# Splitting a VectorE subtraction into four instructions of 512 columns in a graph network kernel

**Profile.** The page is one execution under the profiler, slowest core; times in us unless marked ns, Lnnn a source line. Parts: engine busy times, 40 slices in busy tenths (PEclk is TensorE's granted clock), DMA queues, the critical chain, the costliest instruction groups (busy, mean ns, idle before and its releaser), DMA issues. The chain is left out here.

```text
span 4919.0 us, 113636 instructions
## 1 busy us (share of the span) xinstructions
PE 4577.5 (93%) x33989; PEld 4299.6 (87%) x33989; DVE 4041.2 (82%) x5039; ACT 3556.0 (72%) x6878; POOL 3590.7 (73%) x3396
## 2 busy tenths in 40 slices
PE   7999999999999999999999999999999999998256
PEld 6999999999999999999998999999999999998144
DVE  4888988888898888889888888888988888886335
ACT  3677777777777777777777777777777777777136
POOL 3777777777777777777777777777777777775370
PEclk9999999999999999999999999999999999998578
DMA  8999999999999999999999999999999999996220
GB/s 209 203 220 216 225 217 216 217 220 224 217 223 216 214 215 226 217 215 227 218 226 216 220 218 221 216 221 213 225 218 216 225 219 218 217 220 159 91 76 27
DMA packets 522147, 1010.60 MB, mean 205 GB/s; under 512 B 120832, under 2 KB 379072, under 8 KB 471800
## 3 DMA queue, kind: packets, MB, share of 16 engines
q1 hardware_dynamic: 403544, 758.08, 66.5%
q0 software_dynamic: 112960, 242.16, 21.7%
q10 hardware_dynamic: 5600, 9.83, 0.7%
HBM read 830.78 MB, written 186.16 MB: 207 GB/s over the span
## 5 line engine op out<-in xcount | busy, mean ns | idle before, releaser
L856 PE MATMUL psum<-chi,zhi 128*128 128x256 f32 x7840 | 2202.8, 288 | 0.0
L553 POOL DMA_INDIRECT gq<-qtab,idxs x1568 | 1794.8, 1145 | 477.8 <-issue 474.2
L859 PE MATMUL psum<-clo,zhi 128*128 128x256 f32 x7840 | 2124.8, 280 | 0.0
L548 POOL DMA_INDIRECT gx<-in_xg,idxs x1568 | 1542.1, 984 | 543.6 <-issue 477.3
L858 PE MATMUL psum<-chi,zlo 128*128 128x256 f32 x6272 | 1756.2, 280 | 0.0
L856 PEld LDWEIGHTS psum<-chi,zhi 128*128 128x128 f32 x7840 | 1478.5, 189 | 2.2 <-issue 2.2
L712 DVE TENSOR_TENSOR z<-psum,shb 128x1536 f32<-128x1536 f32 (+1 forms) x784 | 1132.2, 1485 | 418.6 <-PE psum L828 413.8
L859 PEld LDWEIGHTS psum<-clo,zhi 128*128 128x128 f32 x7840 | 1475.5, 188 | 0.0
L858 PEld LDWEIGHTS psum<-chi,zlo 128*128 128x128 f32 x6272 | 1183.1, 189 | 2.0 <-issue 2.0
L601 ACT ACTIVATE zhi<-z 128x1536 fp32r<-128x1536 f32 (+1 forms) x784 | 991.5, 1265 | 2.8 <-DVE z L712 2.2
L739 DVE TENSOR_TENSOR zlo<-z,zhi 128x1536 fp32r<-128x1536 f32 (+1 forms) x784 | 929.2, 1225 | 0.0
(11 more groups left out here) (212 smaller groups left out, 5671.8 us busy)
## 6 DMA issues: line engine op xcount, KB each, us to landing
shb<-shc SPq DMA_DIRECT2D x392, 640.0 KB
shb<-shc SPq DMA_DIRECT2D x392, 512.0 KB
rows<-ot SPq DMA_DIRECT2D x392, 416.0 KB
e<-in_eT SPq DMA_DIRECT2D x392, 128.0 KB
drow<-rankd SPq DMA_DIRECT2D x392, 128.0 KB
gx<-in_xg,idxs POOLq DMA_INDIRECT x1568
gq<-qtab,idxs POOLq DMA_INDIRECT x1568
qtab<-qs ACTq DMA_DIRECT2D x25, 256.0 KB, 5.6
```

The costliest lines, as they stand in the source:

```text
L548: nc.gpsimd.indirect_dma_start(out=gx[:, s, k, :], out_offset=None, in_=xg[:, :], in_offset=bass.IndirectOffsetOnAxis(ap=ids[:, k:k + 1], ...
L553: nc.gpsimd.indirect_dma_start(out=gq[:, s, k, :], out_offset=None, in_=qtab[:, :], in_offset=bass.IndirectOffsetOnAxis(ap=ids[:, TC + k:T ...
L856: mm(tpb[:, k, :], zhi[:, s, j, e], chi[:, j, :], start=(j == 0), stop=False)
L859: last = mm(tpb[:, k, :], zhi[:, s, j, e], clo[:, j, :], start=False, stop=(j == ST - 1))
```

**Timings so far.**

| what | before |
| --- | --- |
| time, median of 3 runs | 4926.42 us (4915.56 to 4927.47) |
| profiled execution, its own time | 4921.03 us |
| its span | 4919.0 us |
| TensorE matmul busy | 4577.5 us (93%) |
| VectorE busy | 4041.2 us (82%) |
| ScalarE busy | 3556.0 us (72%) |
| granted clock of TensorE, mean | 0.963 |
| subtraction L739, all 784 | 929.2 us |
| VectorE's idle time before `kq` (L757), whole span | 116.2 us |
| VectorE's idle time before `z` (L712), whole span | 418.6 us |

**Reference program.**

```python
acc = sh[:, 0:1] * (x_e @ C[:, 0, :])
for s in range(1, S):                      # S = 9
    acc = acc + sh[:, s:s + 1] * (x_e @ C[:, s, :])
return acc * w                             # once for keys, once for values
...
attn = jnp.einsum('ehd,ehd->eh', q[edge_src], k)
# softmax over the edges of a node, weighted sum, output projection, normalisation, a second layer
```

**Modification.** The subtraction that makes `zlo` for the four pairs of harmonics was one instruction over slices 0 to 2 (1536 columns) and one over slice 3 (512 columns). It becomes four instructions of 512 columns, each of which raises `zlo_done`. With the subtraction for the ninth harmonic, which is as before, a chunk now raises `zlo_done` five times (`ST` is 5), so the two waits on it count five for each chunk in place of three.

```diff
                             if c.old(1):
                                 dve.wait_ge(zhi_done, 2 * c.value())
-                                dve.wait_ge(zlo_done, 3 * c.value())
+                                dve.wait_ge(zlo_done, ST * c.value())
...
-                        rest(slice(0, 3))
+                        for j in range(3):
+                            rest(slice(j, j + 1))
                         dve.wait_ge(zhi_done, 2 * n)
-                        rest(slice(3, ST - 1))
+                        for j in range(3, ST - 1):
+                            rest(slice(j, j + 1))
...
                     def tensor_products(t):
                         s, n = t.slot(2), t.value() + 1
-                        pe.wait_ge(zlo_done, 3 * n)
+                        pe.wait_ge(zlo_done, ST * n)
```

**Forecast.** The prediction took TensorE to set the pace in the long stretch of chunks. VectorE's added 63 to 107 us would fit into its waits, with nothing taken off TensorE or ScalarE, so no change: 4926 us, range 4908 to 4946.

**Outcome.** Faster: a run takes 3.2% less time than it did.

The changed kernel takes 4762.49 us, median of 3 runs (4759.57 to 4766.66), against 4926.42 us before: a ratio of the means of 0.9675, 95% interval 0.9651 to 0.9698. It is 3.3% faster; no change was forecast.

A forecast was written before the change was run, and what follows sets the result against it.

The forecast's parts named there:

- additional time of VectorE: VectorE's three small subtractions replacing the long one: 63 to 107 us over 392 chunks, absorbed by waits before kq and next z.
- A faster end: Faster than forecast by over 0.3%, only through gathers that happen to fall better; chance 0.07.
- The strongest way to slower: In chunks without gather stall, late kq makes VectorE set the pace: 0.13 us per chunk, 51 us, 4977 us; slower: 0.15.

**Why the prediction was wrong.**

The main cause of the gain: in the kernel before, GpSimd, which issues eight gathers a chunk, set the pace, and the long subtraction, which reads both inputs from SBUF, held its gathers up. A gather that began under it took up to 2.5 us in place of 0.94, and the query gathers took 1145 ns in the mean, after the change 949 ns. That was shown without any splitting: with the subtraction left at 1536 columns and 1753 ns but one of its inputs read from PSUM in place of SBUF, the kernel took 4765.49 us, like the changed one with 4762.49 and unlike the kernel before with 4926.42. And with the four pieces kept, but the multiplication that makes z reading both inputs from SBUF, it took 5127.73 us.

- **"In the long stretch of chunks TensorE sets the pace."** Wrong, and this is the step that failed. TensorE was 98% busy there (489.92 of 500 us), close enough to look like the bound, but its largest wait, 112.6 us in 36 times for gathers, pointed to another engine. GpSimd's busy time and its issue time filled 2998.1 us of 3000. The prediction never weighs GpSimd, whose busy share was only 73%; the 0.30 us of issue ahead of each gather, which isn't counted as busy, fills the rest.
- **"VectorE gets 63 to 107 us of additional work. Nothing is taken off TensorE or ScalarE."** The first sentence was right: the subtractions rose from 929.2 to 993.4 us, by 64.2. The second left GpSimd out of the account, whose busy time fell by 3590.7 - 3317.0 = 273.7 us; TensorE's fell too, by 55.7 us.
- That the additional time of VectorE fits into its waits was right: its idle time before `kq`, the instruction behind the subtractions, fell from 116.2 to 48.1 us over the span, and TensorE had no wait for VectorE's subtractions.
- **"A faster end would only come from gathers that happen to fall better."** The gathers were the way, but not by chance. The page before had the sign: two kinds of gathers with the same amount of indices, 984 ns the one and 1145 ns the other, the second more often issued where the long subtraction stood.
- The strongest way to slower, VectorE as the pace, did not come: TensorE is busy in all of 500 us (2000 to 2500) after.

The gain ends where TensorE becomes the limit. GpSimd's need fell by about 0.7 us a chunk, from 11.3 to 10.6, a chunk's time only by 0.37, from 11.32 to 10.95. With pieces of 1024, 512 and 512 columns the kernel took 4778.44 us, though its gathers were held up by 0.64 us a chunk, against 0.22 in the changed one: most of the hold-up that four pieces still take away is no longer on the path.

The Trainium skill states in SBUF — State Buffer, "Who interferes with whom", that a VectorE instruction with two SBUF inputs contends with a GpSimd instruction that reads SBUF, and that one with at most one SBUF input, outside the 2-port performance modes, does not contend. This case agrees: the gathers take their row numbers from SBUF; under the multiplication with two SBUF inputs one took 2.53 us, under the same multiplication with one input in PSUM 0.94. The same section of the Trainium skill infers that a `tensor_tensor`, as the subtraction is one, leaves the issuing of DMAs alone; for these gathers the measurement decides, and they are held up.

What stays open: a held-up gather ends 0.82 us behind the end of the instruction it began under, and an undisturbed one takes 0.94 us in all, so the hold-up falls in its first 0.12 us. Whether that is its reading of the row numbers or another early step was not tried.

**What to carry to other kernels.**

Add an engine's issue gaps to its busy time before calling it idle: an engine that is 73% busy and waits for nobody can be the pace-setter, as it was here. Where GpSimd issues gathers, compare the spans of equal gathers; those that are longer may stand under something, and a long VectorE instruction with two SBUF inputs is the first to look for. Put one input into PSUM or cut the instruction into pieces, down to where another engine becomes the limit and no further: a gather waits for the one piece it began under, so the length of a piece is what counts.

**What the runs showed of the hardware.**

- A held-up gather ends a fixed time behind the instruction it began under: 0.82 us behind the long subtraction of 1.75 us, behind the first piece of 0.69 us and behind the multiplication of 1.76 us with two SBUF inputs. In all five traces, every gather that began under a TENSOR_TENSOR of VectorE with two SBUF inputs and took over 0.965 us (3743 of them) ended 0.81 to 0.84 us behind the end of the TENSOR_TENSOR under which it began; later pieces did not hold it again.
- The hold-up is not a matter of chance: in the kernel before, all 377 gathers and lookups that began more than 0.06 us into the long subtraction took over 0.965 us. One that begins together with it is free: at 2356.44 us both began, and the gather took 0.95 us.
- A wait of 2.83 us cost TensorE more than itself: the granted clock behind it was 0.62 over 4.3 us, and when the waits went, TensorE's busy time fell too, by 55.7 us for the same 33989 matmuls.
